# A mixture-of-experts layer on one core: both weights of a block are copied by VectorE, registers are read in twos, and the last sums are dealt out anew

### What is the reference?

```python
mod = (silu(c) @ wmod).reshape(B, 6, 1, E)         # sa, ca, ga, sb, cb, gb; B 4, T 512, E 128
h = layernorm(x) * (1 + ca) + sa
x = x + ga * attention(h)                          # 16 heads of 8, softmax over 512 keys
h = layernorm(x) * (1 + cb) + sb
logits = h @ router_w.T                            # 8 experts
values, experts = top_k(logits, 2)
weights = softmax(values)
h1 = gelu(h @ w1[e].T + b1[e])                     # 512 wide, for each of the token's two experts e
y = h1 @ w2[e].T + b2[e]
x = x + gb * sum(weights * y)
```

### What was edited?

One tile holds both weights of all experts, so that one copy of 1028 columns (before: 516) brings both to a block's own buffer; TensorE's `contract` takes the second weight from there for blocks 17 to 38, and so reads no registers for them. VectorE reads the expert numbers of those blocks two at a time in iterations 14 to 24, before: 22 at once at block 17. ScalarE copies the transposed rows. The output rows of a token are laid out so that a partition loads consecutive rows. Batch 0 is summed whole by VectorE in iterations 36 and 37; batch 1 is scaled by ScalarE and summed by VectorE (before: by GpSimd); of the last batch ScalarE scales the second half.

```diff
+    WX = WB + FC * E
-    FIRST_SUM = (37, 39)
-    SCALE_AT = 35
-    POOL_BATCH = 1
+    READ_AT = 14
+    FIRST_SUM = (36, 37)
...
-        w1_all = sb("w1_all", [P, NX * WB])
-        w2_all = sb("w2_all", [P, NX * FC * E])
+        w_all = sb("w_all", [P, NX * WX])
...
-        w1_blk = [sb(f"w1_blk{r}", [P, WB])[:] for r in range(WR)]
+        w_blk = [sb(f"w_blk{r}", [P, WX])[:] for r in range(WR)]
...
-        def load_experts(engine, kind, r):
+        def load_experts(engine, kind, r, a, end):
...
+        def later_experts(i):
+            a = FULL + 2 * (i - READ_AT)
+            return range(max(a, FULL), min(a + 2, BLOCKS))
...
+                            sp.wait_ge(dest_r, i - XR + 1)
...
-                    rows = y_scr[2 * T * b:2 * T * (b + 1), :].rearrange("(r p) e -> p r e", p=P)
+                    rows = y_scr[2 * T * b:2 * T * (b + 1), :].rearrange("(p r) e -> p (r e)", p=P)
...
-            load_y(range(B - 1), OLD)
+            load_y((0, 2, 1), OLD)
...
-            pool.wait_ge(scaled_r[POOL_BATCH], 2)
-            gated_sum(pool, link, POOL_BATCH, slice(0, TT), scaled=True).then_inc(fin_r[POOL_BATCH], 1)
...
+            def xb_copy(i):
+                act.wait_ge(xbT_ps, i + 1)
+                if i >= 2:
+                    act.wait_ge(h_ps, i - 1)
+                act.copy(xbT[i % 2][:], bank("xb", i)[:, 0:P]).then_inc(xbT_r, 1)
...
+            xb_copy(0)
             for i in range(BLOCKS):
...
+                if LAST.get((i, 0)) in take_act:
+                    take_act[LAST[(i, 0)]](B - 1)
+                if (i, 1) in LAST:
+                    gelu(i)
+                if i + 1 < BLOCKS:
+                    xb_copy(i + 1)
+                if (i, 1) not in LAST:
+                    gelu(i)
+                if LAST.get((i, 1)) in take_act:
+                    take_act[LAST[(i, 1)]](B - 1)
             top_exp(B - 1)
-            for h in range(2):
-                scale_rows(POOL_BATCH, slice(TT // 2 * h, TT // 2 * (h + 1)))
+            for b, h in ((1, 0), (1, 1), (B - 1, 1)):
+                scale_rows(b, slice(TT // 2 * h, TT // 2 * (h + 1)))
...
-                dve.wait_ge(xbT_ps, i + 1)
-                if i >= 2:
-                    dve.wait_ge(h_ps, i - 1)
-                dve.tensor_copy(xbT[i % 2][:], bank("xb", i)[:, 0:P]).then_inc(xbT_r, 1)
...
             def pick_w1(i):
-                if i == FULL:
-                    expert.update(load_experts(dve, mybir.EngineType.DVE, 1))
                 if i >= WR:
                     dve.wait_ge(g_r, i - WR + 1)
-                dve.tensor_copy(w1_blk[i % WR], w1_all[:, bass.ds(expert[i] * WB, WB)]).then_inc(w1_r, 1)
+                if i - WR >= FULL:
+                    dve.wait_ge(yb_ps, i - WR + 1)
+                n = WB if i < FULL else WX
+                dve.tensor_copy(w_blk[i % WR][:, 0:n], w_all[:, bass.ds(expert[i] * WX, n)]).then_inc(w1_r, 1)
...
+                if READ_AT <= i and later_experts(i):
+                    expert.update(load_experts(dve, mybir.EngineType.DVE, 1, later_experts(i).start, later_experts(i).stop))
                 if i in FIRST_SUM:
                     h = FIRST_SUM.index(i)
-                    dve.wait_ge(scaled_r[0], h + 1)
-                    gated_sum(dve, link, 0, slice(TT // 2 * h, TT // 2 * (h + 1)), scaled=True).then_inc(fin_r[0], 1)
-            for b in (2, B - 1):
-                dve.wait_ge(wts_r, b + 1)
-                for h in range(2):
-                    dve.wait_ge(y_in[b][h], 16)
-                    gated_sum(dve, link, b, slice(TT // 2 * h, TT // 2 * (h + 1))).then_inc(fin_r[b], 1)
+                    dve.wait_ge(wts_r, 1)
+                    dve.wait_ge(y_in[0][h], 16)
+                    gated_sum(dve, link, 0, slice(TT // 2 * h, TT // 2 * (h + 1))).then_inc(fin_r[0], 1)
+            dve.wait_ge(wts_r, 3)
+            for h in range(2):
+                dve.wait_ge(y_in[2][h], 16)
+            gated_sum(dve, link, 2, slice(0, TT)).then_inc(fin_r[2], 1)
+            dve.wait_ge(scaled_r[1], 2)
+            gated_sum(dve, link, 1, slice(0, TT), scaled=True).then_inc(fin_r[1], 1)
+            dve.wait_ge(wts_r, B)
+            dve.wait_ge(y_in[B - 1][0], 16)
+            gated_sum(dve, link, B - 1, slice(0, TT // 2)).then_inc(fin_r[B - 1], 1)
+            dve.wait_ge(scaled_r[B - 1], 1)
+            gated_sum(dve, link, B - 1, slice(TT // 2, TT), scaled=True).then_inc(fin_r[B - 1], 1)
...
-            expert = load_experts(pe, mybir.EngineType.PE, 0)
+            expert = load_experts(pe, mybir.EngineType.PE, 0, 0, FULL)
...
-                    last = pe.matmul(y, g_sb[i % 2][:, P * f:P * (f + 1)], w2_all[:, bass.ds(e * (FC * E) + f * E, E)],
+                    at = WB + f * E
+                    w2 = w_all[:, bass.ds(expert[i] * WX + at, E)] if i < FULL else w_blk[i % WR][:, at:at + E]
+                    last = pe.matmul(y, g_sb[i % 2][:, P * f:P * (f + 1)], w2,
                                      start=f == 0, stop=f == FC - 1)
...
-                    if i == FULL - 1:
-                        expert.update(load_experts(pe, mybir.EngineType.PE, 1))
```

More of the change, by code:

```diff
@@ L154, in build @@
         parts = [sb(f"parts_{n}", [P, PARTS, T], BF16) for n in "qk"]
-        early = w1_all[:, 0:2 * B * T].rearrange("p (n b t) -> p n b t", b=B, t=T)
+        early = w_all[:, 0:2 * B * T].rearrange("p (n b t) -> p n b t", b=B, t=T)
         xn = [early[:, 0, c, :].rearrange("p (t e) -> p t e", e=E) for c in range(B)]
         hT = [early[:, 1, c, :] for c in range(B)]
-        room = w2_all[:, 0:2 * B * T].rearrange("p (n b t) -> p n b t", b=B, t=T)
+        room = w_all[:, 2 * B * T:4 * B * T].rearrange("p (n b t) -> p n b t", b=B, t=T)
         rest = [[room[:, n, c, :] for c in range(B)] for n in range(2)]
@@ L282, in build @@
         h2T_r = sem("h2T_r"); lg_ps = sem("lg_ps"); top_r = sem("top_r"); wexp_r = sem("wexp_r")
-        hot_r = sem("hot_r"); px_ps = sem("px_ps"); pos_r = sem("pos_r"); id_r = sem("id_r"); wts_r = sem("wts_r"); scaled_r = [sem(f"scaled_r{b}") for b in range(2)]
+        hot_r = sem("hot_r"); px_ps = sem("px_ps"); pos_r = sem("pos_r"); id_r = sem("id_r"); wts_r = sem("wts_r"); scaled_r = [sem(f"scaled_r{b}") for b in range(B)]
         pad_w = sem("pad_w"); h2b_r = sem("h2b_r"); end_r = sem("end_r"); ent_w = [sem(f"ent_w{r}") for r in range(2)]
@@ L351, in move_part @@
                     engine.dma_start(to[row:row + S], parts[n][at:at + S * PAIRS, part[slot], :]).then_inc(done, 16)
-        def load_experts(engine, kind, r):
+        def load_experts(engine, kind, r, a, end):
             engine.wait_ge(eid_r, r + 1)
-            a, end = PART[r].start, PART[r].stop
             _, values = nc.values_load_multi_w_load_instructions(
@@ L435, in load_y @@
                 for b in batches:
-                    rows = y_scr[2 * T * b:2 * T * (b + 1), :].rearrange("(r p) e -> p r e", p=P)
+                    rows = y_scr[2 * T * b:2 * T * (b + 1), :].rearrange("(p r) e -> p (r e)", p=P)
                     for h in range(2):
-                        half = slice(TT * h, TT * (h + 1))
-                        sp.dma_start(y_room[:, b].rearrange("p t n e -> p (t n) e")[:, half], rows[:, half]).then_inc(y_in[b][h], 16)
+                        half = slice(TT * E * h, TT * E * (h + 1))
+                        sp.dma_start(y_room[:, b].rearrange("p t n e -> p (t n e)")[:, half], rows[:, half]).then_inc(y_in[b][h], 16)
             def store_pads():
@@ L484, in _ @@
                     e = G - FIRST_W
-                    sp.dma_start(w1_all[:, WB * e:WB * (e + 1)], w1b[:, WB * e:WB * (e + 1)]).then_inc(we_in, 16)
-                    sp.dma_start(w2_all[:, FC * E * e:FC * E * (e + 1)],
+                    sp.dma_start(w_all[:, WX * e:WX * e + WB], w1b[:, WB * e:WB * (e + 1)]).then_inc(we_in, 16)
+                    sp.dma_start(w_all[:, WX * e + WB:WX * (e + 1)],
                                  w2T[:, FC * E * e:FC * E * (e + 1)]).then_inc(we_in, 16)
@@ L492, in _ @@
             load_rows(1)
-            load_y(range(B - 1), OLD)
+            load_y((0, 2, 1), OLD)
             load_y((B - 1,), BLOCKS)
-            for b, halves in ((0, 2), (2, 2), (POOL_BATCH, 1)):
-                sp.wait_ge(fin_r[b], halves)
+            for b, pieces in ((0, 2), (2, 1), (1, 1)):
+                sp.wait_ge(fin_r[b], pieces)
                 sp.dma_start(out[b].rearrange("(t p) e -> p t e", p=P),
@@ L549, in _ @@
                       allow_small_or_imprecise_dtypes=True).then_inc(consts, 1)
-            pool.iota(tok_id[:], pattern=[[P, 2], [2 * P, NT]], base=0, channel_multiplier=1,
-                      allow_small_or_imprecise_dtypes=True).then_inc(consts, 1)
+            pool.iota(tok_id[:].rearrange("p n (b t) -> p n b t", b=B), pattern=[[1, 2], [2 * T, B], [2, TT]], base=0,
+                      channel_multiplier=2 * TT, allow_small_or_imprecise_dtypes=True).then_inc(consts, 1)
```

(29 more changed lines are left out.)

### Where does the old version spend its time?

One profiled execution on the slowest core, in us unless ns is written; L12 is line 12 of the kernel. 1 busy time (PEld: TensorE's weight loads), 2 busy tenths in 40 slices (PEclk: granted clock), 3 DMA queues, 4 the chain that ended last, 5 costly groups with the idle time before them and its releaser, 6 DMA issues.

```text
span 337.0 us, 7675 instructions
## 1 busy us (share of the span) xinstructions
PE 281.7 (84%) x2507; PEld 151.8 (45%) x2507; DVE 250.6 (74%) x575; ACT 220.2 (65%) x499; POOL 181.4 (54%) x280
## 2 busy tenths in 40 slices
PE   1818969999998989998999989987898949999910
PEld 1612432222233422232322334336798949999910
DVE  5538767999989899989899997632777614555576
ACT  1331437999987778978789878994545515565850
POOL 6461579637877445856157044550347744455572
PEclk9985995999999999999999999999999969999975
DMA  6111534411134202635254203344004342210723
GB/s 183 41 47 37 164 107 125 133 49 48 52 108 127 82 19 65 174 100 170 80 143 122 68 20 99 105 152 105 27 26 113 86 121 55 74 46 21 210 71 116
DMA packets 35030, 31.11 MB, mean 92 GB/s; under 512 B 5567, under 2 KB 28931, under 8 KB 34992
## 3 DMA queue, kind: packets, MB, share of 16 engines
q1 hardware_dynamic: 32160, 26.04, 27.4%
q0 software_dynamic: 2400, 4.28, 4.0%
q10 hardware_dynamic: 432, 0.30, 0.4%
HBM read 16.69 MB, written 12.60 MB: 87 GB/s over the span
## 4 chain that ended last, share of the span: by engine, by line
PE 56%; DVE 18%; SPq 8%; ACT 8%; issue 6%; DMA 3%; POOL 0%; DVEq 0%; POOLq 0%; ACTq 0%
PE pv L1314 15%; PE mxp L1419 10%; PE ring L1298 9%; PE mxp L1429 7%; SPq L351 5%; PE mxp L1287 5%; DVE mcol L973 5%; ACT probs L832 5%; PE ring L1328 2%; SPq L383 2%; ACT o_sb L785 2%; DMA k_scr<-parts_k 1%; PE ring L1343 1%; DVE probs L242 1%; PE ring L1410 1%
## 5 line engine op out<-in xcount | busy, mean ns | idle before, releaser
L973 DVE TENSOR_REDUCE mcol<-mxp 128x2 f32<-128x1024 f32 x128 | 149.3, 1220 | 17.9 <-PE mxp L1287 17.0
L832 ACT ACTIVATE probs<-ring 128x512 f32<-128x512 f32 x256 | 139.1, 598 | 23.4 <-PE ring L1298 20.9
L1314 PE MATMUL pv<-probs,vcur 128*32 128x256 f32 x1024 | 82.3, 394 | 5.0 <-ACT o_sb L785 4.2
L1287 PE MATMUL mxp<-ks,qs 48*128 48x512 bf16 x256 | 73.6, 400 | 12.2 <-DMA ks<-parts_k 7.0
L1298 PE MATMUL ring<-qs,ks 51*128 51x512 bf16 x256 | 78.9, 390 | 2.9 <-DMA qs<-mrow 1.9
L857 ACT ACTIVATE g_sb<-mxp,w_blk 128x128 f32<-128x128 f32 x156 | 44.6, 369 | 41.0 <-PE mxp L1419 39.3
L675 POOL DMA_INDIRECT y_scr<-probs,dest x39 | 38.2, 979 | 36.1 <-DVE dest L1136 30.7
L1419 PE MATMUL mxp<-xbT,w_blk 128*128 128x128 f32 x312 | 43.5, 284 | 7.3 <-issue 4.6
L1314 PEld LDWEIGHTS pv<-probs,vcur 128*32 128x32 f32 x1024 | 20.9, 108 | 56.2 <-issue 36.9
L1419 PEld LDWEIGHTS mxp<-xbT,w_blk 128*128 128x128 f32 x312 | 39.5, 199 | 8.6 <-issue 4.7
L1429 PE MATMUL mxp<-w_all,g_sb 128*128 x312 | 42.2, 279 | 0.4 <-ACT g_sb L857 0.4
(11 more groups left out here) (203 smaller groups left out, 319.0 us busy)
## 6 DMA issues: line engine op xcount, KB each, us to landing
q_scr<-parts_q SPq DMA_DIRECT2D x24, 128.0 KB
k_scr<-parts_k SPq DMA_DIRECT2D x24, 128.0 KB
ks<-k_scr SPq DMA_DIRECT2D x28, 96.0 KB, 2.2
qs<-q_scr SPq DMA_DIRECT2D x28, 96.0 KB, 2.3
v_all<-slots_scr SPq DMA_DIRECT2D x39, 64.5 KB, 1.9
w_all<-in_w1b SPq DMA_DIRECT2D x8, 258.0 KB
w_all<-in_w2T SPq DMA_DIRECT2D x8, 256.0 KB
probs<-y_scr SPq DMA_DIRECT2D x8, 256.0 KB, 4.3
```

The lines of the kernel that those rows point to most:

```text
L832: act.activation(probs[:, kt, j, :], bank("sc", NS * G + n)[:], ACT.Exp, scale=EXP_SCALE).then_inc(p_ready, 1)
L973: dve.tensor_reduce(mcol[G % 2][:, :, u], mxp[u % 2][:], AX_X, ALU.max, negate=True).then_inc(mx_used, 1)
L1287: last = pe.matmul(mxp[u % 2][:, a, :], qs[g][rows, pr, P * qt:P * (qt + 1)], ks[g][rows, pr, :], start=True, stop=True)
L1314: last = pe.matmul(pv[32 * j:32 * (j + 1), cols], vcur[G % 2][:, kt, j, :], probs[:, kt, j, cols], start=kt == 0 and c == 0, stop=kt == TT ...
```

### How fast was the old version?

| | before |
|---|---|
| median of 3 runs | 336.86 us |
| the profiled execution, its time and its span | 338.76 us, 337.0 us |
| busy, share of the span: TensorE, VectorE, ScalarE, GpSimd | 84%, 74%, 65%, 54% |
| first layer ends, blocks begin | about 232 us |
| last matmul ends | about 322 us |
| a block's rows, median from issue to landing | 1.9 us |
| output rows by token (256 KB), median from issue to landing | 4.3 us |

### Faster or slower?

New time over old: 0.9636, so faster.

| | before | after |
|---|---|---|
| median | 337.69 us (4 runs) | 325.45 us (4 runs, 323.8 to 326.87) |
| ratio, 95% interval | 1 | 0.9636 [0.9553, 0.9719] |
| the profiled execution, its span | 337.0 us | 324.2 us |
| output rows by token, median from issue to landing | 4.3 us | 3.5 us |

The account below looks back on a forecast made before the run. The prediction took TensorE to bound the second layer's blocks at 1.89 us each. Its terms summed as 336.9 - 7 + 1 - 2.5 = 328.4 us, with a range of 325.0 to 332.5 us.

Parts of the forecast that it names:

- TensorE sets the pace: Second-layer blocks: TensorE is the bound, with 8 + 8 matmuls and a transpose taking 1.89 us a block.
- The hole and its clock: Ahead of block 16: taking TensorE's 22 reads away removes 4.37 us and about 2.7 us of lower-clock matmuls, minus 7.
- hidden behind the landing of block 17's rows: At block 17: rows land near 269.5 us, so most of TensorE's 2.7 us of saved waits for the row copy is lost.
- Those waits: TensorE's waits for VectorE's copy of the transposed rows, which ScalarE now makes, were put at 2.7 us.
- VectorE is close to its limit: In eleven blocks with reads: VectorE needs 1.76 us and some waits, just under TensorE's 1.89; this may cost 1 us.
- The end gains 2.5 us: Last sums: no time shared with GpSimd's sum, half the scaling on ScalarE, longer row runs, batch 1's sum on VectorE; minus 2.5.
- The way to the other side: In 22 late blocks: VectorE takes 2.4 us each and sets the pace, losing 11 us, 339 us; slower by over 1%: 0.03.

### Why the time fell, and where the prediction was right and wrong

The main cause is the place of the register reads. Before, TensorE and VectorE each read 22 expert numbers in one go, at the same time, TensorE ahead of block 16's matmuls and VectorE ahead of block 17's weight copy; TensorE ran nothing for 4.6 us and then, for 5.5 us, matmuls at a granted clock of 0.53 of full speed. The stretch from block 16's transpose to block 38's took 48.95 us, and takes 42.12 us now. Reads in twos on both engines, put into the old kernel with nothing else changed, bring that stretch to 41.72 us and the kernel from 337.7 to 331.9 us. The second cause is the copy of the transposed rows: with it put back on VectorE alone, the stretch from the last attention batch's transposes to block 16's takes 36.87 us (before: 36.88; after: 32.78), and the kernel 330.2 us against 325.5. The regrouped sums give 1.4 us at the end: with them put back, the stretch from block 38's transpose to the end takes 19.54 us against 18.10.

- **TensorE sets the pace, 1.89 us a block.** Right: after the change TensorE is busy for 42.07 of the 42.12 us between blocks 16 and 38.
- **The hole and its clock are worth 7 us.** Right in size: 7.2 us with the reads alone changed, 6.8 in the changed kernel, where 0.4 goes to a wait for block 17's rows. The reason was only half of it. The prediction credited TensorE's reads alone and took VectorE's reads in twos for a small price. With VectorE reading 22 at once and TensorE none, that stretch is 47.58 us: TensorE waits 2.3 us, until the weights of block 17 are copied, and the low clock behind it costs 3.2 us more. Both engines' reads had to be spread. And the second weight's copy, which takes the reads off TensorE, was not needed for it: with TensorE reading in twos the stretch is 42.36 us.
- **What TensorE no longer waits for VectorE's row copy is hidden behind the landing of block 17's rows.** This is the step that failed, and the largest error. The prediction kept the landing at 269.5 us, its place before. But the landing comes at the end of a chain that starts in the same blocks: VectorE wrote the last batch's slot numbers at 251.3 us and writes them at 247.7 us now; the scatters and the fetch follow, the fetch was asked for at 267.6 us and is at 264.2 us now, and the rows land at 266.0 us. TensorE waits 0.2 us for them, which costs 0.4 with what follows it. Of the 4.1 us of the early blocks 3.7 stayed.
- **Those waits are 2.7 us.** Too small: they were worth 4.1 us. The eight matmuls behind a wait took 1.16 us in the chain, in place of 0.89; five times 0.27 is 1.35, and 2.7 + 1.35 = 4.05.
- **VectorE is close to its limit and costs 1 us.** It cost nothing that a trace shows. The wide copy takes 0.69 us, not 0.86, and even with the row copy back on VectorE the stretch from block 16 to 38 takes 41.71 us, 28.92 of them busy VectorE.
- **The end gains 2.5 us.** Right in direction, but 1.5 us. Without GpSimd's sum VectorE's operations are no longer stretched to 1.4 to 1.8 us, and what follows the last scatter is 2.95 us shorter than with the old sums. But the sums in iterations 36 and 37 hold back block 37's bias sum by 0.9 us, and its scatter takes 1.82 us beside a 1024-wide operation of VectorE, in place of 0.97: the last scatter starts 3.88 us after the last block's second multiplication begins, against 2.37 us with the old sums. What now sets the end is that scatter and the load behind it, and VectorE waits 2.1 us for the rows. What the new layout of the output rows gives was not measured alone.
- **The sum.** Forecast were 7 - 1 + 2.5 = 8.5 us, measured in the two traces 6.8 + 4.1 + 1.5 = 12.4 us, and 0.35 us ahead of the blocks. The largest term was right. The missing 4.1 us are the early blocks, which the prediction put at nothing: 2.7 by the step on the landing, 1.4 by the price of the waits. The two smaller misses, 1 us too much for VectorE and 1 us too much for the end, cancel by luck. The way to the other side (VectorE at 2.4 us a block, 339 us) did not come: the late blocks pass in 1.90 us.

### What carries over to other kernels?

Read registers a few at a time between other work, on every engine that TensorE depends on, and look for all engines that stop at the same point: taking one stop away may give little while the other stays (the stretch of 48.9 us still took 48.8 us with TensorE's reads at once alone, 47.6 with VectorE's alone, and 41.7 to 42.4 with neither). When an earlier wait is removed, ask for each later data arrival whether the chain that produces it starts before or after that wait; if it starts after, it moves too. And price a wait of TensorE at its length plus what is slower behind it: here 0.27 us behind a short wait, and 2 to 3 us at the lower clock behind waits of 4.6 and 2.3 us.

### What did the runs show of the hardware?

- 22 reads of a register from SBUF in one go stopped TensorE for 4.6 us and VectorE for 5.2 us, 0.21 and 0.24 us each. Two reads of TensorE between matmuls made a block up to 0.13 us longer in the changed kernel, and in the old one, with both engines' reads in twos, blocks stayed at 1.90 us.
- The granted clock fell close to its lower level after a stop of TensorE of 2.3 us, and was 0.56 over the next 7 us; after the stop of 4.6 us it was 0.53 over 5.5 us. The shorter stop was followed by the longer slow stretch. Behind the waits of up to 1.06 us in the early blocks it stayed at 1.00 (over all of stage A, with the row copy on VectorE).
- VectorE's 256-wide operations of the sums took 1.37 us beside GpSimd's 512-wide ones, and 0.42 otherwise; GpSimd's issue of a scatter took 1.82 us beside VectorE's 1024-wide multiplication, and 0.97 to 1.15 otherwise at the end of the blocks.
- A VectorE copy of 1028 columns takes 0.69 us against 0.42 for 516: twice the width costs 1.6 times.
